# A two-stage feed-forward kernel, unrolled: pieces of two and four sequences, a token-major second product, three lists of tiles and gates on rows

**Trace summary.** The page is one execution under the profiler, slowest core; times in us unless marked ns, Lnnn a source line. Parts: engine busy times, 40 slices in busy tenths (PEclk is TensorE's granted clock), DMA queues, the critical chain, the costliest instruction groups (busy, mean ns, idle before and its releaser), DMA issues.

```text
span 323.0 us, 5181 instructions
## 1 busy us (share of the span) xinstructions
PE 235.7 (73%) x1138; PEld 181.2 (56%) x1138; DVE 188.3 (58%) x471; ACT 178.7 (55%) x265; POOL 187.9 (58%) x203
## 2 busy tenths in 40 slices
PE   8984999889778235899999999797979978600000
PEld 2663776667556111688888888676867866500000
DVE  3569898578475560177767766384365465401790
ACT  4987687578470230387676767466646556101730
POOL 3009577877777773005776777664645756761560
PEclk9999899979979857599999999999979999955555
DMA  4395235229511163466767777858646755114971
GB/s 139 105 336 161 72 104 153 87 83 282 178 52 42 59 220 129 165 211 224 263 213 243 236 263 271 283 211 282 204 159 227 271 186 211 33 33 147 359 227 48
DMA packets 32611, 57.90 MB, mean 179 GB/s; under 512 B 5544, under 2 KB 15920, under 8 KB 32594
## 3 DMA queue, kind: packets, MB, share of 16 engines
q1 hardware_dynamic: 23778, 43.76, 38.8%
q0 software_dynamic: 4608, 8.54, 8.2%
q10 hardware_dynamic: 4208, 5.42, 6.3%
HBM read 20.56 MB, written 13.02 MB: 104 GB/s over the span
## 4 chain that ended last, share of the span: by engine, by line
POOL 23%; issue 23%; DMA 23%; PE 18%; SPq 3%; DVE 3%; ACT 2%; POOLq 2%; DVEq 0%; ACTq 0%
POOL slots L583 15%; DMA results<-rows,back_now 14%; PE hp L359 9%; PE dn L372 7%; POOL results L603 6%; DMA slots<-y_rows,slot 4%; DMA ffn<-results 2%; POOL ffn L624 2%; PE dx L1069 2%; SPq L450 1%; DMA ffn_raw<-in_w2T 1%; SPq L451 1%; PE tr L1084 1%; DVE cexp L859 1%; DMA picked<-slots 1%
## 5 line engine op out<-in xcount | busy, mean ns | idle before, releaser
L603 POOL DMA_INDIRECT results<-rows,back_now x80 | 87.5, 1093 | 49.2 <-POOL back_now L595 20.7
L583 POOL DMA_INDIRECT slots<-y_rows,slot x64 | 68.3, 1068 | 22.2 <-issue 20.1
L359 PE MATMUL hp<-xs,w 128*128 128x512 f32 (+1 forms) x288 | 67.7, 372 | 12.1 <-DVE xs L950 12.1
L406 DVE TENSOR_TENSOR hs<-hid,hs 128x1024 fp32r<-128x1024 f32 (+1 forms) x64 | 69.6, 1087 | 7.8 <-ACT hs L397 6.6
L387 ACT ACTIVATE hid<-hp 128x1024 f32<-128x1024 f32 (+1 forms) x48 | 42.4, 883 | 52.3 <-PE hp L359 46.4
L372 PE MATMUL dn<-hs,w 128*128 128x512 f32 (+1 forms) x288 | 66.3, 366 | 0.0
L359 PEld LDWEIGHTS hp<-xs,w 128*128 128x128 f32 x288 | 50.7, 197 | 23.1 <-issue 9.6
L397 ACT ACTIVATE hs<-hid 128x1024 fp32r<-128x1024 f32 (+1 forms) x64 | 60.9, 952 | 1.1
L372 PEld LDWEIGHTS dn<-hs,w 128*128 128x128 f32 x288 | 47.6, 190 | 7.3
L959 DVE COPY rows<-tr 128x512 f32<-128x512 f32 (+1 forms) x24 | 14.5, 602 | 38.6 <-POOLq L568 37.0
L359 PE MATMUL hp<-xs,fc 128*128 128x512 f32 x96 | 29.4, 449 | 0.0
(11 more groups left out here) (123 smaller groups left out, 247.2 us busy)
## 6 DMA issues: line engine op xcount, KB each, us to landing
w<-ffn SPq DMA_DIRECT2D x48, 512.0 KB, 3.9
ffn<-results SPq DMA_DIRECT2D x16, 256.0 KB, 5.8
picked<-slots ACTq DMA_DIRECT2D x14, 264.0 KB, 3.3
x_raw<-in_xT SPq DMA_DIRECT2D x8, 256.0 KB, 3.2
cexp_raw<-in_cexpT SPq DMA_DIRECT2D x32, 64.0 KB
out<-ffn SPq DMA_DIRECT2D x8, 256.0 KB, 3.6
results<-rows,back_now POOLq DMA_INDIRECT x80
picked<-slots ACTq DMA_DIRECT2D x8, 132.0 KB
```

Of the source, the lines that this page charges most:

```text
L359: mm = pe.matmul(dst, weight[:, w, cols], xs[:, st.parity, v, 0:width], start=m == 0, stop=m == len(passes) - 1)
L406: dve.tensor_tensor(by_block(k, st, hs[:, st.parity, 1, g, :]), by_block(k, st, hid[:, g, :]), by_block(k, st, hs[:, st.parity, 0, g, :].b ...
L583: pool.indirect_dma_start(out=slots, out_offset=bass.IndirectOffsetOnAxis(ap=slot[:, u, n:n + 1], axis=0), in_=y_rows[:, u, k, r, :], in_o ...
L603: pool.indirect_dma_start(out=results, out_offset=bass.IndirectOffsetOnAxis(ap=back_now[:, u, r:r + 1], axis=0), in_=rows[:, u, r, :], in_ ...
```

**Starting point.**

| | before |
|---|---|
| median of 3 runs | 323.47 us (321.67 to 323.78) |
| the profiled execution: time, span | 324.72 us, 323.0 us |
| TensorE matmul busy | 235.7 us (73%) |
| VectorE, ScalarE, GpSimd busy | 188.3, 178.7, 187.9 us |
| scatter to `slots` (L583), 64 | 68.3 us busy, mean 1,068 ns |
| scatter to `results` (L603), 80 | 87.5 us busy, mean 1,093 ns |

**Task.**

```python
# first net: 96 shared outputs, 32 from the expert of the sequence (16 experts)
h = gelu(x @ fc1_w.T + fc1_b)                      # 128 -> 512
shared = h @ fc2_w.T + fc2_b                       # 512 -> 96
expert_x = h @ experts_w[indices].T + experts_b[indices]   # 512 -> 32, by sequence
y = concatenate([shared, expert_x], axis=-1)
# second net: 8 experts, the two best of each token
top_v, top_i = top_k(y @ router_w.T, 2)
g = softmax(top_v)
for e in range(8):
    w_e = sum(where(top_i == e, g, 0.0), axis=-1)
    out = out + gelu(y @ expert_w1[e].T) @ expert_w2[e].T * w_e[:, None]
return x + out
```

**Change tried.** The program is written out in Python loops instead of hardware loops. Stage A takes four pieces of two sequences and six of four; its second product has tokens on the output's partitions (256 columns: both halves of the weights side by side), so that rows come out directly and ScalarE and VectorE add the two halves; rows are then turned for the score. Buffers of rows grow from two to three. Tiles are listed three times: 3 wide ones after piece 6 of 0 to 9, 4 after piece 8, 9 wide and 7 narrow ones after the last. The gate of each copy rides in its row (ScalarE's Tanh), and the tile's rows are scaled by it before they are scattered, half by ScalarE, half by VectorE. VectorE alone does the last sums. The diff is cut to TensorE's second product, GpSimd's scatters, the scaling of rows, the tile loop of SyncE, the order of VectorE behind the last piece (from picked_low(0)) and the last sums.

```diff
+PIECES = (2, 2, 2, 2, 4, 4, 4, 4, 4, 4)
+LIST_PIECE = (6, 8, LAST)
+LIST_WIDE = (3, 4, 9)
+NARROW = 7
+XB, YB, WB, PB, RB = 3, 4, 3, 3, 3
...
+            def down(p, h):
+                pe.wait_ge(a_lo, 2 * (p + 1))
+                pe.wait_ge(a_clo, 2 * p + h + 1)
+                wait(pe, a_y, 2 * (p - 1) + h + 1)
+                for i, r in enumerate(range(half(p, h).start, half(p, h).stop)):
+                    seq, o = FIRST[p] + r, 2 * h + i
+                    pe.matmul(dd[:, o, :], hot[:, seq:seq + 1].to_broadcast((CEXP + 1, P)), bias[:, :, :].rearrange("p w d -> p (w d)"),
+                              start=True, stop=False)
+                    for f in range(FB):
+                        g, n = f // GB, f % GB
+                        for w in range(2):
+                            mm = pe.matmul(dd[:, o, :], hs[:, p % 2, w, g, n * TILE + r * P:n * TILE + (r + 1) * P],
+                                           cond2[:, o, f, :, :].rearrange("p w d -> p (w d)"),
+                                           start=False, stop=f == FB - 1 and w == 1)
+                mm.then_inc(a_down, 1)
...
-            run_pairs(pool, CHUNKS, spread)
+            for p in range(NP):
+                pool.wait_ge(a_copy, p + 1)
+                pool.wait_ge(a_gate, TOPK * (p + 1))
+                pool.wait_ge(a_slot, p + 1)
+                for r in range(PIECES[p]):
                     for k in range(TOPK):
                         n = r * TOPK + k
                         pool.indirect_dma_start(
+                            out=slots, out_offset=bass.IndirectOffsetOnAxis(ap=slot[:, p, n:n + 1], axis=0),
+                            in_=y_rows[:, p % YB, k, r, :], in_offset=None).then_inc(s_spread[p], 16)
+            for t in range(TILES):
+                pool.wait_ge(c_rows_act, t + 1)
+                pool.wait_ge(c_rows_dve, min(t + 1, WIDE))
+                for r in range(blocks(t)):
+                    if t and r == blocks(t) // 2:
+                        pool.wait_ge(s_zout[(t - 1) % 2], 16 * scattered(t - 1))
+                        pool.sem_inc(s_done, 1)
                     pool.indirect_dma_start(
+                        out=results, out_offset=bass.IndirectOffsetOnAxis(ap=back_row[:, t, r:r + 1], axis=0),
+                        in_=rows[:, t % RB, r, :], in_offset=None,
+                        bounds_check=TOPK * TOKENS - 1, oob_is_err=False).then_inc(s_zout[t % 2], 16)
...
+            def rows_act(t):
+                act.wait_ge(c_turn, t + 1)
+                wait(act, s_done, t - RB + 1)
+                for r in range(RPT // 2):
+                    ins = act.activation(rows[:, t % RB, r, :], turned(r), ACT.Copy, scale=back_gate[:, t, r:r + 1])
+                ins.then_inc(c_rows_act, 1)
...
+            for t in range(TILES):
+                if t == LIST_START[2]:
+                    sp.wait_ge(s_fillout, 16 * (EXP + 1))
+                for n in range(3):
+                    if t == LIST_START[n]:
+                        sp.wait_ge(s_list, n + 1)
+                        landed(LIST_PIECE[n - 1] + 1 if n else 0, LIST_PIECE[n] + 1)
...
+                pick(t)
...
+            picked_low(0)
+            place_pairs(LAST - 2)
+            choose(LAST - 1)
+            mark(LAST - 1)
+            tile_low(0, 0)
+            place_pairs(LAST - 1)
+            choose(LAST)
+            tile_low(0, 1)
+            mark(LAST)
+            picked_low(1)
+            early_list(1)
+            place_pairs(LAST)
...
-            for g in range(GROUPS):
-                finish(g)
+            for c in range(CHUNKS):
+                dve.wait_ge(s_z[c], 16)
+                dve.tensor_tensor(z[:, c, 0, :], z[:, c, 0, :], z[:, c, 1, :], ALU.add).then_inc(s_sum, 1)
+                dve.wait_ge(s_sum, c + 1)
+                dve.tensor_tensor(z[:, c, 0, :], z[:, c, 0, :],
+                                  x_rows[:, c * RPT:(c + 1) * RPT, :].rearrange("p s d -> p (s d)"), ALU.add)\
+                   .then_inc(s_fin, 1)
```

More of the change, by code:

```diff
@@ L24 @@
 from contextlib import ExitStack
+from itertools import accumulate
 import concourse.bass as bass
@@ new lines @@
+FILL_ROW = (EXP * ROOM + 1) * UNIT
+FAR = 1 << 20
+PIECES = (2, 2, 2, 2, 4, 4, 4, 4, 4, 4)
+NP = len(PIECES)
+LAST = NP - 1
+FIRST = (0, *accumulate(PIECES))
+LIST_PIECE = (6, 8, LAST)
+LIST_WIDE = (3, 4, 9)
+NARROW = 7
+WIDE = sum(LIST_WIDE)
+TILES = WIDE + NARROW
+LIST_START = (0, *accumulate(LIST_WIDE))
+MAXF = TOKENS // TILE
+for _n in (0, 1):
+    assert TOPK * FIRST[LIST_PIECE[_n] + 1] * P - EXP * (TILE - 1) > (LIST_START[_n + 1] - 1) * TILE
+assert (TOPK * TOKENS + EXP * (UNIT - 1)) // UNIT <= 2 * WIDE + NARROW and NARROW == EXP - 1
@@ L111, in wait, with blocks, scattered, loads_of_cexp @@
+POOL_EXP = 2
+XB, YB, WB, PB, RB = 3, 4, 3, 3, 3
+def blocks(t):
+    return RPT if t < WIDE else RPT // 2
+def scattered(t):
+    return sum(blocks(i) for i in range(t % 2, t + 1, 2))
+def loads_of_cexp(p):
+    return sum(PIECES[p % 2:p + 1:2])
+def half(p, h):
+    n = PIECES[p]
+    return slice(h * n // 2, (h + 1) * n // 2)
+def place_of(p, h):
+    return slice(2 * h, 2 * h + PIECES[p] // 2)
 def wait(eng, sem, value):
-    if not isinstance(value, int) or value > 0:
+    if value > 0:
         eng.wait_ge(sem, value)
[L117 to L127, removed]
@@ L130, in run_tiles @@
[L130 to L155, removed]
@@ new lines, in aligned @@
+        def aligned():
+            return (nc.sbuf_base + 31) // 32 * 32
+        base = aligned()
+        sb("stage", [P, 3 * TOKENS])
+        ends = tuple(base + 4 * n for n in accumulate(
+            (RPT * FB * 2 * P, YB * TOPK * RPT * ROW, 2 * HID, FB * SHARED, 2 * RPT * FB * PART, RPT * P)))
+        assert ends[-1] <= base + 12 * TOKENS
+        cond2 = at("cond2", [P, RPT, FB, 2, P], base, F32R)
+        y_rows = at("y_rows", [P, YB, TOPK, RPT, ROW], ends[0])
+        fc1 = at("fc1", [P, 2, HID], ends[1], F32R)
@@ new lines, in build @@
+        w1 = sb("w1", [P, WB, 2, HID], F32R)
+        w2 = sb("w2", [P, WB, 2, HID], F32R)
+        base = aligned()
+        xs = sb("xs", [P, XB, 2, TILE], F32R)
+        xs_raw = at("xs_raw", [P, XB, 2, TILE], base)
+        base = aligned()
+        hs = sb("hs", [P, 2, 2, GB, GB * TILE], F32R)
+        hs_raw = at("hs_raw", [P, 2, 2, GB, GB * TILE], base)
+        yT = sb("yT", [P, TILE])
+        rows = sb("rows", [P, RB, RPT, P])
+        picked = sb("picked", [P, PB, RPT, ROW])
+        filler = sb("filler", [P, RPT, ROW])
@@ L264, in build @@
-        skipped = sb("skipped", [P, TILES, EXP])
-        owner_f = sb("owner_f", [P, TILES])
+        full_of = sb("full_of", [P, EXP])
+        upto = sb("upto", [P, EXP])
+        below = sb("below", [P, EXP])
+        left = sb("left", [P, EXP])
+        taken = [sb(f"taken{n}", [P, EXP]) for n in range(3)]
+        origin = sb("origin", [P, EXP])
+        jump = sb("jump", [P, EXP])
+        passed = sb("passed", [P, MAXU, EXP])
+        skipped = sb("skipped", [P, MAXU, EXP])
+        where_f = sb("where_f", [P, MAXU])
@@ L283, in build @@
[L283 to L288, removed]
-        s_xrows = sem("s_xrows")
-        s_xin = [sem(f"s_xin{n}") for n in range(2)]
-        s_cexp = [sem(f"s_cexp{n}") for n in range(2)]
-        s_pool_w = [sem(f"s_pool_w{n}") for n in range(2)]
-        s_pool_hi, s_pool_lo = sem("s_pool_hi"), sem("s_pool_lo")
@@ L364, in pe_down @@
-        def pe_down(pe, k, st, g, products, last_inc, between=None):
-            wait(pe, k.lo, 2 * st.value + g + 1)
-            width = k.width(st)
-            for dst, weight in products:
-                for n in range(GB):
-                    f = g * GB + n
-                    for m, (w, v) in enumerate([(0, 1), (1, 0), (0, 0)]):
-                        mm = pe.matmul(dst, weight(w, f), hs[:, st.parity, v, g, n * TILE:n * TILE + width],
-                                       start=(f == 0 and m == 0), stop=(f == FB - 1 and m == 2))
-                if between and dst is products[0][0]:
-                    between()
-            if last_inc:
-                mm.then_inc(k.down, 1)
@@ L410, in first_slot @@
[L410 to L426 removed]
+        two_banks = dd[:, :, :].rearrange("p r d -> p (r d)")
@@ new lines, in build @@
+        a_down, a_tmp, a_y, a_turn, a_yT, a_score, a_copy, a_gap, a_gate, a_either, a_rank, a_slot =\
+            (sem(n) for n in ("a_down", "a_tmp", "a_y", "a_turn", "a_yT", "a_score", "a_copy", "a_gap", "a_gate",
+                              "a_either", "a_rank", "a_slot"))
+        s_chain = sem("s_chain")
+        s_go = sem("s_go")
+        s_spread = [sem(f"s_spread{n}") for n in range(NP)]
+        s_list, s_end, s_fillout = (sem(n) for n in ("s_list", "s_end", "s_fillout"))
+        s_pick = [sem(f"s_pick{n}") for n in range(PB)]
@@ new lines, in build @@
+        s_w1 = [sem(f"s_w1{n}") for n in range(WB)]
+        s_w2 = [sem(f"s_w2{n}") for n in range(WB)]
```

(321 more changed lines are left out.)

1096 lines of the change are left out of this document (370 added, 726 removed).

**Effect.** Change in run time: -8.1%.

The changed kernel takes 300.1 us (median of 10 runs, 294.31 to 302.05) against 322.81 us for the kernel before, measured with it. The ratio is 0.9189, with a 95% interval of 0.9141 to 0.9238.

The account below looks back on a forecast made before the run. The prediction took GpSimd and what waits for its scatters, not TensorE, as the bound: 135 us for stage A's scatters, 130 for sending back, 25 for the tail and 1 for launch make 291 us, range 273 to 313.

Parts of the forecast that it names:

- a term of the sum: Sending rows back to results: 16 wide tiles at 6.04 us and 7 narrow at 4.78, 130 us in all.
- one statement on who sets the pace: Sending back: GpSimd sets the pace, 6.04 us a wide tile, with TensorE ahead of it by three buffers.
- tile 0's products near 100 us: Early tiles: tile 0 starts once 40 scatters have landed, about 100 us with landing, pick and split, against 131.75.
- the scatter at 122.48: Stage A before the change: read as the last of its scatters issued, with its landing ending at 126.1 us.
- the fortieth scatter: Stage A: 37 + 40 x 1.36 puts it at 91 us; tile 0 may start after its landing.
- way to a slower kernel: Stage A: new ScalarE and VectorE work stretches four-sequence steps from 11 to 15 us; end 327 us; chance of slower 0.07.
- the tail: From the first load of results to the end: 25 us instead of 27, without GpSimd's additions and the scaling.
- the term for sending back: Rows to results after stage A: 6.04 us a wide tile, 4.78 a narrow one, 130 us in all.
- the lead: Tile stage: TensorE is ahead of GpSimd by three buffers, though its own wide-tile pitch is 6.47 us.
- the start of sending back: After stage A's scatters, which GpSimd finishes before sending a row back: near 135 us, the sum's first term.
- the sum of 290: Whole kernel: 135 to the end of stage A's scatters, 130 sending back, 25 tail; launch adds 1.

**Why the prediction was right, and where a step of it missed.**

The prediction was 291 us (273 to 313), and 300.1 was measured. The direction, the range and the main cause held; a term of the sum was mis-sized, and one statement on who sets the pace did not hold.

The main cause of the measured outcome is that tiles run while stage A's last rows are still being scattered, so that GpSimd has rows to send back as soon as it has scattered the last ones. It stood idle for 22.2 us at that place before the change and 0.3 after it. With the tiles held back until all of stage A's scatters had landed, and on every engine put behind its work of stage A, the kernel took 313.9 us and GpSimd stood idle for 29.0 us there: its ratio to the kernel before is 0.969 instead of 0.919, so 16 of the 26 us gained are this. The prediction forecast tile 0's products near 100 us instead of 131.75 (they began at 105.4, against 131.8 before) and said that this is not all gain, since GpSimd finishes stage A's scatters first, near 135 us, later than before (the last one started at 137.4, against 123.7). Both held within 6 us. Two of its readings are off: the scatter at 122.48 that it took for stage A's last is the last but one, and the fortieth scatter, put at 91 us, started at 95.8, although the first came 5 us sooner than before. Its way to a slower kernel, a stage A whose last scatter comes at about 170 us, did not come about.

The second part is the tail. It was forecast at 25 us instead of 27, from the additions of GpSimd and the scaling that go away. The 27 is counted from 295.8, which the prediction took for the first load of results; that load was issued at 293.5, right behind the last landing at 293.4. From the landing of the last row the tail took 29.6 us before and 22.3 after: 7.3 less, where 2 were forecast. The reason given was incomplete. GpSimd's drain at the end of the program is recorded with 8.6 us before and 9.0 after. Before the change it came behind GpSimd's last addition and ended 4.9 us after the last store had landed; after the change it lies under the loads. With the second addition given back to GpSimd alone the kernel took 304.8 us, 8 us more by its ratio of 0.944 and 4.7 by the medians, and the drain ended 6.7 us behind the last store.

The third part is the stage that sends rows back, 143.3 us from the first scatter to the last before and 134.6 after. With seven wide and seven narrow tiles alternating again and two buffers of rows instead of three, it took 141.8 us and the kernel 302.7, some 5 us more than the changed one; either of the two alone cost nothing that can be told. The changed kernel also has one narrow tile less (78 scatters instead of 80), and no run shows what that is worth. The three parts, 16, 8 and 5 us, make 29 us of the 26, as each is measured by taking it out of the changed kernel: with the tiles held back the first row goes back at 158.1, later than the 148.0 of the kernel before.

The step that failed is the term for sending back: "a wide tile costs landing plus two scatters, 3.52 + 2.52 = 6.04 us, a narrow one 3.52 + 1.26 = 4.78", 130 us in all, "with TensorE ahead of it by three buffers". It took 136.7 us, from 139.4 to the last landing at 276.1. The first six wide tiles took 47.5 us instead of 36: TensorE was not ahead, since it had stood for 9.1 us until 134.0 for the first pick of the second list, and GpSimd waited 4.9 us for the rows of tile 1. With the 2 MB load of the input's rows moved from tile 7 to the last tile they took 44.2 us, so some 3 of the 11 us go with that load. The other ten took 63.0 us, 6.3 each, which is TensorE's own pitch of 6.35 from tile to tile and not GpSimd's 6.04. The prediction itself had TensorE at 6.47 us a tile, slower than its 6.04, and counted on the lead to cover that. GpSimd in time, one wide tile and the start of the next, then the last scatters of all:

```profile
199.65 1.14 POOL L422 DMA_INDIRECT results<-rows,back_row  x1 [0.94 <-ACT rows L568]
...
204.06 0.98 POOL L422 DMA_INDIRECT results<-rows,back_row  x1 [0.30 <-issue]
205.99 1.14 POOL L422 DMA_INDIRECT results<-rows,back_row  x1 [0.94 <-ACT rows L568]
...
271.06 0.98 POOL L422 DMA_INDIRECT results<-rows,back_row  x1 [0.68 <-issue]
272.35 0.98 POOL L422 DMA_INDIRECT results<-rows,back_row  x1 [0.30 <-issue]
274.01 0.98 POOL L422 DMA_INDIRECT results<-rows,back_row  x1 [0.69 <-issue]
```

The four scatters of the wide tile take 5.4 us, to 205.04, and then GpSimd waits 0.94 us for ScalarE's copy of the next tile's rows; it does not wait for a landing: the third scatter of the next tile, which has to follow the landing of this tile's last one, goes out at 208.73 with no gap beyond the usual 0.3 us. The seven narrow tiles took 26.2 us instead of 33.5. The last four began 3.0 to 3.3 us apart: the second scatter of a tile (274.01) waits for the landing of the tile before (271.06), which so took less than the 3.52 us assumed, and the DMA engines were busy for 0.30 of the time from 250 to 270 us, against 0.78 in the 20 us before. So +11 and +3 on the wide tiles, -7 on the narrow ones; with +4 on the start of sending back and -3 on the tail the sum of 290 becomes the span of 298.4. That the time came out so near is in part luck: terms 18 us too short stand against terms 10 us too long.

Which engine sets the pace stays partly open. With that 2 MB load moved away from the picks that it held up, TensorE's stall went and the end did not move (299.2 us), but the load then held up the landing of the narrow tiles' rows. In that run GpSimd went from scatter to scatter with gaps of 0.3 us for the same wide tiles, its scatters took up to 1.8 us each, and a tile still took 6.3 us.

On ScalarE the prediction's way to a slower kernel had Tanh between Gelus as one of its costs. The trace of the changed kernel has a single table load, of 1,283 ns, for all Gelus and 20 Tanhs, so nothing was paid for going from one to the other; the Tanhs themselves took 0.2 us each. "ScalarE: Activation LUTs" of the Trainium skill, section "What ACT_TABLE_LOAD costs", gives about 1,283 ns for a load, and the trace agrees.

**What to carry to other kernels.**

When one engine serves two stages in its program's order, look at the gap between its last work for the first and its first work for the second: filling that gap with early tiles was worth 16 us here, though the first stage itself ended later. Keep an engine with a long drain out of the last few microseconds, even where its work there is small: a second addition on GpSimd made the kernel 5 to 8 us slower here, and its drain ended 6.7 us after the last store. A third buffer and an order of tiles stood in for each other here: losing one cost nothing that can be told, losing both some 5 us.

**What the runs showed of the hardware.**

GpSimd's drain at the end of a program took 9.0 us in the changed kernel, where nothing of GpSimd's stands right ahead of it. With GpSimd's additions right ahead, its record starts before the last of them ends: 8.6 us in the kernel before, 7.3 of them behind that addition, and 11.4 us with the second addition given back, 9.1 of them behind it. ScalarE's took 0.6 us and TensorE's 0.5 us in the changed kernel.

The landing of a scatter of 128 rows took different times: 2.1 us for the last one of the changed kernel, with nothing beside it, 3.5 us in a busy stretch of the kernel before (at 206.41), and 6.94 us beside the 2 MB load moved to the last tile. "DMA: Bandwidth & Descriptors" of the Trainium skill, section "Anatomy of one DMA", states a fixed cost of about 2.0 us for one DMA issued from GpSimd; the undisturbed 2.1 us agrees with it. In the changed kernel a pick issued right behind the 2 MB load on the same queue took 5.53 us to issue instead of 0.36, and 9.77 us to land instead of 2.78.
